# Sort on one core: four list buffers, the second feature product behind the next counting, and the square root of the next statistics ahead of the last features copy

## Chip, core and metric

The kernel runs on one core of a Trainium2 chip. The metric is the device time of one execution in microseconds: 3635.37 us, the median of three runs (3632.08 to 3639.43).

## What is computed

12500 nodes with 256 features each; 212500 edges (`src`, `dst`, `edge_weight`); they come in order of `dst`, while the sums go by `src`. Each node's features are normalised and multiplied by a weight matrix, each edge adds the product row of its `dst`, times its weight, to its `src`, and a mixture of 8 experts (top 2) follows.

```python
def _L0_gnn_ref(H, edge_index, edge_vals, W, b):
    HW = H @ W
    row, col = (edge_index[0], edge_index[1])
    msgs = edge_vals[:, None] * HW[col]
    AHW = jax.ops.segment_sum(msgs, row, num_segments=N_NODES)
    return AHW + b
...
x = x + _L0_gnn_ref(_layernorm(x, axis=-1), edge_index, edge_weight, L0_gnn_W, L0_gnn_b)
x = x + _L0_ffn_ref(_layernorm(x, axis=-1)[None], ...)[0]
```

## The kernel before

The program has two stages. The first sorts the edges into lists by node tile (98 tiles of 128 nodes) and, beside it, makes the rows `features` = norm(x) W in HBM. The second gathers those rows list by list (L573), sums them with one-hot matmuls (L1348), and runs the router and the experts. It starts once the last list has landed and SyncE has read the lists back (L384).

The sort is 32 rounds (`ROUNDS`) of 52 columns of 128 edges (`RC` = `BC` x `SUBS` = 13 x 4). The engines run their own instruction streams, in order, and meet at semaphores. Rounds 0 to 24 (`ROUNDS0` = 25) also carry feature work: four groups of 125 nodes a round. One round k goes like this.

VectorE (`sort_round`, L736 to L781): L740 multiplies the counts that TensorE has left in PSUM with the round's one-hot `eq4` (it waits for `s_before`); L675 makes the one-hot for round k+1; L745 reduces; L681 weights the one-hot of round k+1 into `ohp`, which TensorE's counting for k+1 needs (`s_ohp`); L749 to L770 make each edge's slot and the one-hots `oh`; L721 and L727 make the statistics of the round's nodes; L776 and L778 write `M`, after all placings of round k-1 (`s_main`); L733 and L734 finish the scales from ScalarE's square root (`s_std0`).

TensorE (`sort_round`, L1288 to L1301): `before(k + 1)` (L1249, L1251) counts for the next round in PSUM banks 0 to 3; then four placings (`place`, L1261, 13 matmuls each) into banks 4 and 5 in turn, from `oh` and `M`; behind placings 1 and 3 stand `transpose_x` (recorded at L1236) of the first and second half of the nodes, behind placings 2 and 4 `feature_product` (L1284, 8 fp32 matmuls) of the first and second half, which waits for ScalarE's copy of the transposes (`s_xT0`).

ScalarE (`sort_round`, L1141 to L1153): `norm0` (L1121, four instructions) normalises the nodes when VectorE's scales are there (`s_rs0`); then for each placing `lists_out` (L1102 to L1108: the list's place in HBM `list_at`, the list `listed`, the count, the room left), with `xT0_out` (L1129) behind lists 1 and 3 and `features_out` (L1137, and a DMA from ScalarE's queue) behind lists 2 and 4; then `std0(k + 1)` (L1113). `listed` and `list_at` have two buffers, one for each side (`h` = s % 2): even lists grow from a tile's far end, odd ones from its near end, so ScalarE's third list of a round waits for the landing of the first, the fourth for that of the second.

GpSimd (`append`, L521 to L536) writes each list to HBM with an indirect DMA (L527) when ScalarE has made it and the list before it on the same side has landed (a later list overwrites the unused end of the one before). SyncE loads x for round k+2 after `norm0` of round k and sends three blocks of zeros (512 KB each) to `expert_in` behind each load (L358, L361).

Of the kernel before, what the change touches and what calls it, by code (L numbers as in the profile page):

```python
# [6 lines left out]
f32 = mybir.dt.float32  # L7
bf16 = mybir.dt.bfloat16
i32 = mybir.dt.int32
ALU = mybir.AluOpType  # L10
ACT = mybir.ActivationFunctionType
# [35 lines left out]
def ceil_div(a, b):  # L47
    return -(-a // b)
# [28 lines left out]
def gnn_moe(nc, x, src, dst, edge_weight, gnn_W, gnn_b, gamma, beta, Wr, br, W1, b1_cols, W2, b2, out):  # L77
    P = 128
# [7 lines left out]
    TILES = ceil_div(N, P)  # L86
# [8 lines left out]
    BC, SUBS = 13, 4  # L95
    RC = BC * SUBS
    ROUNDS = ceil_div(COLS + 1, RC)
# [11 lines left out]
    SL = 40  # L109
# [41 lines left out]
    with ctx:  # L151
        def sb(name, shape, dt=f32):
            return ctx.enter_context(nc.sbuf_tensor(name, shape, dt))

        def sem(name):
            return ctx.enter_context(nc.semaphore(name))

        def sem2(name):
            return [sem(f"{name}{s}") for s in range(2)]
# [4 lines left out]
        edge_lists = nc.dram_tensor("edge_lists", [TILES * CAP, 2], f32, kind="Internal").ap()  # L164
# [38 lines left out]
        def in_pairs(z):  # L203
            return z.rearrange("p c (h f) -> p c h f", f=2)
        M_bf = M.rearrange("p c w -> p (c w)").bitcast(bf16).rearrange("p (c w) -> p c w", c=RC)
        words_f = [w.bitcast(f32) for w in (word0, word1)]
        listed = [sb(f"listed{s}", [P, 4 * SL], bf16) for s in range(2)]
        list_at = [sb(f"list_at{s}", [P, 1], i32) for s in range(2)]
        list_base = sb("list_base", [P, 2])
        room = [sb(f"room{s}", [P, 1]) for s in range(2)]  # L210
        counts = sb("counts", [P, ROUNDS * SUBS])
# [39 lines left out]
         s_room) = map(sem, (  # L251
             "s_ready s_eq4 s_ohp s_before s_prod s_word_f s_word s_digit_up s_digit s_slot_of s_oh s_at s_m1 s_m s_main s_lists "
             "s_room").split())
        s_list_st = sem2("s_list_st")

        s_over, s_over_ps, s_flag = map(sem, "s_over s_over_ps s_flag".split())
        (s_sums_zero, s_column, s_wide_T, s_same, s_column_ps, s_feat_ld, s_sum_ld, s_column_sum, s_column_st,
# [24 lines left out]
        def hold(engine, semaphore, value):  # L282

            engine.wait_ge(semaphore, value)
            engine.sem_inc(s_held, 1)
# [47 lines left out]
        def _(sp):  # L333
# [40 lines left out]
            for n in range(2 * ZPR * (ROUNDS0 // 2 - 1), zeroing):  # L374
                zero_slots(n)

            for s in range(2):
                sp.wait_ge(s_list_st[s], 16 * (ROUNDS * SUBS // 2))

            for s in range(2):  # L380
                sp.wait_ge(s_hw_st[s], 16 * ROUNDS0)
# [118 lines left out]
        def _(pool):  # L500
            q = nc.gpsimd
# [16 lines left out]
            pool.sem_inc(s_pool_const, 1)  # L518


            def append(n, h, first):  # L521

                hold(pool, s_lists, n + 1)
                if not first:

                    hold(pool, s_list_st[h], (n - h) * 8)
                q.indirect_dma_start(out=edge_lists, out_offset=bass.IndirectOffsetOnAxis(ap=list_at[h][0:TILES, 0:1], axis=0),  # L527
                                     in_=listed[h][0:TILES, :].bitcast(f32), in_offset=None,
                                     compute_op=ALU.bypass).then_inc(s_list_st[h], 16)

            pool.wait_ge(s_cleared, 16 * 3)
            for s in range(SUBS):
                append(s, s % 2, s < 2)
            with pool.Fori(1, ROUNDS) as i:
                for s in range(SUBS):
                    append(i * SUBS + s, s % 2, False)  # L536


            for s in range(2):
# [52 lines left out]
            for p in range(PAIRS):  # L592
                gather_tile(2 * p)
                ended = [i for i, (_, b) in enumerate(PARTS) if b == p - 1]
                for i in ended:
                    a, b = PARTS[i]
# [4 lines left out]
                for i in ended:  # L601
                    a, b = PARTS[i]
# [22 lines left out]
            last = len(PARTS) - 1  # L625
# [465 lines left out]
        def _(act):  # L1091
            a = nc.scalar
            act.wait_ge(s_zero, 1)

            def lists_out(n, h, first):

                act.wait_ge(s_main, n + 1)
                if not first:

                    act.wait_ge(s_room, n - 1)  # L1100
                    hold(act, s_list_st[h], (n - h) * 8)
                a.activation(list_at[h][0:TILES, :], room[h][0:TILES, :], ACT.Identity, scale=1.0 if h else -1.0,  # L1102
                             bias=list_base[0:TILES, h:h + 1])
                a.activation(listed[h][0:TILES, :].rearrange("p (s j f) -> p s j f", s=SL, j=2),
                             ps[0:TILES, 4 + h, 0:4 * SL].rearrange("p (j s f) -> p s j f", j=2, f=2),
                             ACT.Copy).then_inc(s_lists, 1)
                a.activation(counts[0:TILES, bass.ds(n, 1)], ps[0:TILES, 4 + h, 4 * SL + 1:4 * SL + 2], ACT.Copy)
                a.activation(room[h][0:TILES, :], ps[0:TILES, 4 + h, 4 * SL + 1:4 * SL + 2], ACT.Relu, scale=-1.0,  # L1108
                             bias=room[h][0:TILES, :]).then_inc(s_room, 1)

            def std0(i):
                act.wait_ge(s_var0, i + 1)
                a.activation(small0[0:R0, 32:36], small0[0:R0, 25:32:2], ACT.Sqrt, bias=eps[0:R0, :]).then_inc(s_std0, 1)  # L1113
# [11 lines left out]
            def xT0_out(m, h, first):  # L1125
                act.wait_ge(s_xT0_ps, m + 1)
                if not first:
                    act.wait_ge(s_hw_ps, m - 1)
                a.activation(xT0[h].rearrange("p a b -> p (a b)"), ps[:, 6, 0:T0 * R0], ACT.Copy).then_inc(s_xT0, 1)  # L1129

            def features_out(m, h, first):

                act.wait_ge(s_hw_ps, m + 1)
                if not first:

                    act.wait_ge(s_hw_st[h], (m - h) * 8)
                a.activation(hw_sb[h].rearrange("p t d -> p (t d)"), ps[0:R0, 7, :], ACT.Copy).then_inc(s_hw, 1)  # L1137
                act.wait_ge(s_hw, m + 1)
                act.dma_start(feat_rounds[:, bass.ds(m * 2, 2), :], hw_sb[h]).then_inc(s_hw_st[h], 16)

            def sort_round(k, par, first, feat, feat_next):  # L1141
                if feat:
                    norm0(k, par, first)
                for s in range(SUBS):
                    lists_out(k * SUBS + s, s % 2, first and s < 2)
                    if feat and (s + 1) % FQ == 0:
                        j = (s + 1) // FQ - 1
                        if j % 2 == 0:
                            xT0_out(k * 2 + j // 2, j // 2, first)
                        else:  # L1150
                            features_out(k * 2 + j // 2, j // 2, first)
                if feat_next:
                    std0(k + 1)  # L1153

            act.wait_ge(s_pool_const, 1)
            std0(0)
# [75 lines left out]
        def _(pe):  # L1232
# [8 lines left out]
            def before(k, first):  # L1241

                pe.wait_ge(s_ohp, k + 1)
                if not first:

                    pe.wait_ge(s_prod, k)
                for s in range(SUBS):
                    at = (s % PB) * BC * HB_
                    mm(ps[:, s // PB, at:at + BC * HB_], lower_bf[:, :], ohp[:, s * BC:(s + 1) * BC, :], start=True, stop=False)  # L1249
                    for c in range(BC - 1):  # L1250
                        last = mm(ps[:, s // PB, at + (c + 1) * HB_:at + BC * HB_].rearrange("p (c b) -> p c b", b=HB_),  # L1251
                                  ones_bf[:, :], ohp[:, s * BC + c, None, :].broadcast_to([P, BC - 1 - c, HB_]),
                                  start=False, stop=(c == BC - 2))
                    last.then_inc(s_before, 1)
# [21 lines left out]
            def feature_product(i, h):  # L1276

                pe.wait_ge(s_xT0, i * 2 + (h + 1))
                if not (isinstance(i, int) and i == 0 and h == 0):

                    pe.wait_ge(s_hw, i * 2 + h)
                for t in range(2):
                    for k in range(KD):
                        last = mm(ps[0:R0, 7, D * t:D * t + D], xT0[h][:, t * KD + k, :],  # L1284
                                  Wg[:, k, :], start=(k == 0), stop=(k == KD - 1))
                last.then_inc(s_hw_ps, 1)

            def sort_round(k, par, first, last, feat):  # L1288

                if not last:  # L1290
                    before(k + 1, False)
                pe.wait_ge(s_oh, k + 1)
                pe.wait_ge(s_m, k + 1)
                for s in range(SUBS):
                    place(k * SUBS + s, s, par, first and s < 2)
                    if feat and (s + 1) % FQ == 0:
                        j = (s + 1) // FQ - 1
                        if j % 2 == 0:
                            transpose_x(k, j // 2)
                        else:  # L1300
                            feature_product(k, j // 2)  # L1301

            pe.wait_ge(s_ready, 1)
            before(0, True)
            sort_round(0, 0, True, False, True)
            sort_round(1, 1, False, False, True)
            FP = ROUNDS0 // 2
# [4 lines left out]
            if ROUNDS > ROUNDS0 + 1:  # L1312
                sort_round(ROUNDS0, 1, False, False, False)
                with pe.Fori(FP + 1, ROUNDS // 2 - 1) as i:
                    sort_round(i * 2, 0, False, False, False)
                    sort_round(i * 2 + 1, 1, False, False, False)
                sort_round(ROUNDS - 2, 0, False, False, False)
            sort_round(ROUNDS - 1, 1, False, True, False)

            pe.wait_ge(s_hw, 2 * ROUNDS0)  # L1320
# [150 lines left out]
```

## Time and profile before

| | us |
|---|---|
| median of three runs | 3635.37 |
| the profiled execution | 3637.52 |
| its span on the core | 3635.8 |
| TensorE matmul busy | 2556.5 (70%) |
| GpSimd busy | 2363.3 (65%) |
| VectorE busy | 1691.1 (47%) |
| ScalarE busy | 620.3 (17%) |
| granted TensorE clock, mean | 0.838 |

The shares are means over two stages with different limits, so the change is to be read in the sort alone, by views cut to its stretch of time. A granted clock of 1.00 is 2.4 GHz, 0.50 is 1.2 GHz. In the waits, an engine's idle time is put down to what ended last; in the timeline it stands in brackets behind the instruction it precedes.

### The profile page before, as it was taken

What the parts mean: (1) busy time and instruction counts of PE and PEld (TensorE: products, weight loads), DVE (VectorE), ACT (ScalarE), POOL (GpSimd) and SP (SyncE); (2) the same over time, 40 slices, a digit from 0 to 9 for tenths busy, and PEclk for the clock granted to TensorE, in tenths of its full rate; (3) what the DMA queues carried; (4) which work ended last, traced back from release to release, by engine and by line L of the source; (5) the groups of instructions that cost most, each with busy time, mean ns of one, the idle gap of its engine ahead of it and who ended that gap; (6) DMA issues with size and microseconds to landing.
All of it is one profiled execution on the core that took longest, in us unless ns stands there. A gap on an engine that the chain in (4) does not pass through costs nothing.

```text
span 3635.8 us, 42167 instructions
## 1 busy us (share of the span) xinstructions
PE 2556.5 (70%) x13306; PEld 2181.9 (60%) x13306; DVE 1691.1 (47%) x4278; ACT 620.3 (17%) x1546; POOL 2363.3 (65%) x2396
## 2 busy tenths in 40 slices
PE   4888883444537777558888558987579885986763
PEld 3666673333426666447777447876468774875652
DVE  9888897333423444424444333444324443333233
ACT  1444431000001111101111111111112121121110
POOL 1333335777777777777777777777777777746346
PEclk8888887677768888779998779998789997998886
DMA  3444412333345565456665456565367654767776
GB/s 125 150 150 150 150 57 53 106 116 116 116 151 173 185 191 171 126 159 203 194 194 167 127 180 196 185 208 160 120 194 237 203 174 148 221 200 244 225 241 211
DMA packets 413580, 606.81 MB, mean 167 GB/s; under 512 B 66764, under 2 KB 315043, under 8 KB 413395
## 3 DMA queue, kind: packets, MB, share of 16 engines
q0 software_dynamic: 112288, 299.43, 27.7%
q1 hardware_dynamic: 250277, 255.65, 22.1%
q10 hardware_dynamic: 50830, 49.51, 4.0%
q8 instruction: 85, 1.39, 0.2%
q14 instruction: 100, 0.82, 0.1%
HBM read 461.01 MB, written 143.37 MB: 166 GB/s over the span
## 4 chain that ended last, share of the span: by engine, by line
POOL 55%; issue 20%; DMA 9%; PE 9%; DVE 4%; SPq 2%; ACT 1%; ACTq 0%; POOLq 0%; DVEq 0%
POOL U L573 49%; POOL expert_in L585 5%; DMA edge_lists<-listed,list_at 4%; DMA out<-U 4%; PE ps L1251 3%; PE ps L1284 2%; PE ps L1403 2%; PE ps L1261 1%; DMA U<-in_b_cols 1%; PE ps L1390 1%; DVE U L778 1%; PE ps L1249 0%; POOL U L613 0%; DMA U<-expert_in 0%; ACT U L1129 0%
## 5 line engine op out<-in xcount | busy, mean ns | idle before, releaser
L573 POOL DMA_INDIRECT U<-features,U x1862 | 1798.1, 966 | 573.5 <-issue 567.0
L1348 PE MATMUL ps<-U 128*128 128x256 f32 x3724 | 983.2, 429 | 717.5 <-DMA U<-features,U 717.4
L1348 PEld LDWEIGHTS ps<-U 128*128 128x128 f32 x3724 | 808.0, 219 | 880.6 <-DMA U<-features,U 692.4
L1403 PE MATMUL ps<-U 128*128 128x256 f32 x2240 | 530.0, 390 | 8.2 <-ACT U L1188 8.0
L1390 PE MATMUL ps<-U 128*128 128x256 f32 x2240 | 508.4, 379 | 2.8 <-DVE U L934 2.8
L881 DVE TENSOR_SCALAR U<-iota_row,U 128x128 f32<-128x128 f32 x1862 | 487.4, 361 | 15.3 <-PE ps L1348 14.2
L1403 PEld LDWEIGHTS ps<-U 128*128 128x128 f32 x2240 | 428.6, 197 | 71.7 <-ACT U L1188 12.4
L934 DVE COPY U<-ps 128x512 f32<-128x512 f32 x140 | 96.8, 691 | 800.0 <-PE ps L1236 799.9
L1390 PEld LDWEIGHTS ps<-U 128*128 128x128 f32 x2240 | 423.6, 189 | 65.7 <-DVE U L934 5.3
L527 POOL DMA_INDIRECT edge_lists<-listed,list_at x128 | 183.9, 1437 | 418.7 <-issue 340.8
L1188 ACT ACTIVATE U<-ps,U 128x256 f32<-128x256 f32 x560 | 235.2, 471 | 1200.1 <-PE ps L1390 1200.1
L613 POOL DMA_INDIRECT U<-expert_out,slot x196 | 187.9, 959 | 213.1 <-DVE U L1038 160.4
L941 DVE TENSOR_TENSOR U<-ps,U 128x512 f32<-128x512 f32 x140 | 96.8, 691 | 401.9 <-PE ps L1403 401.9
L585 POOL DMA_INDIRECT expert_in<-U,slot x196 | 191.7, 978 | 59.7 <-issue 59.7
L1236 PE MATMUL ps<-ident,U 128*128 128x128 f32 (+1 forms) x956 | 144.4, 282 | 99.5 <-DMA U<-in_b_cols 71.1
L1284 PE MATMUL ps<-Wg,U 128*125 128x256 f32 x400 | 134.5, 494 | 76.3 <-ACT U L1129 73.1
L1236 PEld LDWEIGHTS ps<-ident,U 128*128 128x128 f32 (+1 forms) x956 | 115.9, 148 | 117.9 <-DMA U<-in_b_cols 76.4
L1261 PE MATMUL ps<-U 128*98 128x162 bf16 x1664 | 151.2, 247 | 34.7 <-DVE U L778 27.8
L1261 PEld LDWEIGHTS ps<-U 128*98 128x98 bf16 x1664 | 140.1, 134 | 39.3 <-issue 35.3
L1284 PEld LDWEIGHTS ps<-Wg,U 128*125 128x125 f32 x400 | 92.8, 244 | 101.6 <-ACT U L1129 84.8
L1178 ACT ACTIVATE U<-ps 128x512 f32<-128x512 f32 x49 | 29.3, 599 | 701.3 <-PE ps L1236 701.3
L1251 PE MATMUL ps<-U,ones_bf 128*128 128x312 bf16 (+11 forms) x1536 | 147.4, 248 | 0.0
(161 smaller groups left out, 1760.8 us busy)
## 6 DMA issues: line engine op xcount, KB each, us to landing
U<-in_W SPq DMA_DIRECT2D x188, 512.0 KB, 4.2
expert_in<-zeros SPq DMA_DIRECT2D x70, 512.0 KB, 6.3
U<-expert_in SPq DMA_DIRECT2D x140, 256.0 KB
expert_out<-U ACTq DMA_DIRECT2D x140, 256.0 KB, 4.2
U<-features,U POOLq DMA_INDIRECT x1862
residual<-U SPq DMA_DIRECT2D x49, 256.0 KB, 5.0
U<-residual SPq DMA_DIRECT2D x49, 256.0 KB, 3.2
U<-in_x SPq DMA_DIRECT2D x25, 500.0 KB
```

The costliest lines, as they stand in the source:

```text
L573: q.indirect_dma_start(out=gathered[:, s * CPT + c, :], out_offset=None, in_=features[:, :], in_offset=bass.IndirectOffsetOnAxis(ap=src_ro ...
L585: q.indirect_dma_start(out=expert_in[:, :], out_offset=bass.IndirectOffsetOnAxis(ap=slot[0:n, 2 * j + t, k:k + 1], axis=0), in_=tok_ring[0 ...
L613: q.indirect_dma_start(out=y_ring[0:n, 4 * r + 2 * t + k, :], out_offset=None, in_=expert_out[0:G0[part_of(j) + 1] * GT, :], in_offset=bas ...
L881: last = v.tensor_scalar(onehot_w[:, s * CPT + c, :], iota_row[:, :], row_f[:, u:u + 1], edge_wf[:, u:u + 1], ALU.is_equal, ALU.mult)
L1188: a.activation(hT[:, k, :], ps[:, HB + k // 2, GT * (k % 2):GT * (k % 2) + GT], ACT.Gelu, bias=b1g[:, h, k:k + 1]).then_inc(s_h, 1)
L1236: return nc.tensor.transpose(out_, in_, ident[0:n, 0:n])
L1251: last = mm(ps[:, s // PB, at + (c + 1) * HB_:at + BC * HB_].rearrange("p (c b) -> p c b", b=HB_), ones_bf[:, :], ohp[:, s * BC + c, None, ...
L1261: last = mm(ps[0:TILES, 4 + s % 2, 0:2 * MW], oh[par][:, s * BC + c, :], M_bf[:, s * BC + c, :], start=(c == 0), stop=(c == BC - 1))
L1284: last = mm(ps[0:R0, 7, D * t:D * t + D], xT0[h][:, t * KD + k, :], Wg[:, k, :], start=(k == 0), stop=(k == KD - 1))
L1348: last = mm(ps[:, AGG + s, 0:D], onehot_w[:, s * CPT + c, :], gathered[:, s * CPT + c, :], start=(c == 0), stop=(c == CPT - 1))
L1390: last = mm(ps[:, HB + k // 2, GT * (k % 2):GT * (k % 2) + GT], W1g[:, KD * h + j, k * P:(k + 1) * P], xT[:, j, :], start=(j == 0), stop=( ...
L1403: last = mm(ps[:, YB, j * D:(j + 1) * D], hT[:, k, j * P:(j + 1) * P], W2g[:, KH * h + k, :], start=(k == 0), stop=(k == KH - 1))
```

## The change

`listed` and `list_at` get four buffers instead of two, each with its landing semaphore. ScalarE waits for the landing of the list four before; GpSimd waits for the landing of the list two before, on the same side, as it did. On TensorE the counting of rounds 0 and 1 is issued ahead of round 0, each round issues `before(k + 2)` behind its fourth placing instead of `before(k + 1)` ahead of its first, and the second `feature_product` of a round stands behind that counting. On ScalarE `std0(k + 1)` stands ahead of the second `features_out` of round k.

```diff
-        listed = [sb(f"listed{s}", [P, 4 * SL], bf16) for s in range(2)]
-        list_at = [sb(f"list_at{s}", [P, 1], i32) for s in range(2)]
+        LB = 4
+        listed = [sb(f"listed{s}", [P, 4 * SL], bf16) for s in range(LB)]
+        list_at = [sb(f"list_at{s}", [P, 1], i32) for s in range(LB)]
...
-        s_list_st = sem2("s_list_st")
+        s_list_st = [sem(f"s_list_st{s}") for s in range(LB)]
...
-            def append(n, h, first):
-
-                hold(pool, s_lists, n + 1)
-                if not first:
-
-                    hold(pool, s_list_st[h], (n - h) * 8)
...
+            def append(k, s):
+
+                b, same_side = s % LB, (s - 2) % LB
+                hold(pool, s_lists, k * SUBS + (s + 1))
+                if not (isinstance(k, int) and k == 0 and s < 2):
+
+                    hold(pool, s_list_st[same_side], k * (SUBS // LB * 16) + (s + 2) // LB * 16)
...
-            def lists_out(n, h, first):
-
+            def lists_out(k, s):
+
+                n, h, b = k * SUBS + s, s % 2, s % LB
                 act.wait_ge(s_main, n + 1)
-                if not first:
+                if not (isinstance(k, int) and n < 2):
 
                     act.wait_ge(s_room, n - 1)
-                    hold(act, s_list_st[h], (n - h) * 8)
...
+                if not (isinstance(k, int) and n < LB):
+
+                    hold(act, s_list_st[b], k * (SUBS // LB * 16) + s // LB * 16)
...
                         if j % 2 == 0:
                             xT0_out(k * 2 + j // 2, j // 2, first)
-                        else:
-                            features_out(k * 2 + j // 2, j // 2, first)
+                        elif j == 1:
+                            features_out(k * 2, 0, first)
                 if feat_next:
                     std0(k + 1)
+                if feat:
+                    features_out(k * 2 + 1, 1, first)
...
-                if not last:
-                    before(k + 1, False)
                 pe.wait_ge(s_oh, k + 1)
                 pe.wait_ge(s_m, k + 1)
...
                         if j % 2 == 0:
                             transpose_x(k, j // 2)
-                        else:
-                            feature_product(k, j // 2)
+                        elif j == 1:
+                            feature_product(k, 0)
+                if not last:
+                    before(k + 2, False)
+                if feat:
+                    feature_product(k, 1)
 
             pe.wait_ge(s_ready, 1)
             before(0, True)
+            before(1, False)
             sort_round(0, 0, True, False, True)
...
-                sort_round(ROUNDS - 2, 0, False, False, False)
+                sort_round(ROUNDS - 2, 0, False, True, False)
```

## Rows read from the trace of the kernel before

**Rows 1.** Busy time by stretch: start:end, length, each engine's busy time, clock, DMA

```profile
60.00:492.60 432.60, 354.17 (x3073) 301.86 (x3074) 368.74 (x553) 175.54 (x600) 135.74 (x96) 0.88 0.45 148
492.60:579.40 86.80, 63.04 (x648) 56.98 (x648) 82.37 (x79) 20.97 (x104) 36.85 (x24) 0.86 0.06 15
```

**Rows 2.** Waits, 60 to 493 us: who waited for whom, us, times, longest

```profile
ACT list_at L1102 <- DMA edge_lists<-listed,list_at: 89.2, 42, 3.9
...
PE ps L1284 <- ACT U L1129: 73.1, 25, 3.6
...
DVE U L740 <- PE ps L1251: 59.0, 23, 3.5
```

**Rows 3.** The chain that ended last, one round of it: start, us, what

```profile
298.25 6.19 DMA edge_lists<-listed,list_at
...
304.55 0.08 ACT list_at L1102
...
305.78 3.42 PE ps L1284 x8
...
313.42 0.98 PE ps L1261 x13
```

**Rows 4.** Timeline, VectorE's L740 alone: start, us, instruction, idle before it

```profile
60.00 1.56 DVE L740 TENSOR_TENSOR U<-ps,U 128x1352 f32<-128x1352 f32 x1
...
295.55 1.57 DVE L740 TENSOR_TENSOR U<-ps,U 128x1352 f32<-128x1352 f32 x1 [2.23 <-PE ps L1251]
...
313.45 1.57 DVE L740 TENSOR_TENSOR U<-ps,U 128x1352 f32<-128x1352 f32 x1 [2.27 <-PE ps L1251]
...
477.26 1.57 DVE L740 TENSOR_TENSOR U<-ps,U 128x1352 f32<-128x1352 f32 x1 [2.20 <-PE ps L1251]
492.63 1.56 DVE L740 TENSOR_TENSOR U<-ps,U 128x1352 f32<-128x1352 f32 x1
509.22 1.57 DVE L740 TENSOR_TENSOR U<-ps,U 128x1352 f32<-128x1352 f32 x1 [1.66 <-PE ps L1251]
```

**Rows 5.** Timeline of the round that begins at 295.55, all engines

```profile
296.31 0.59 PE L1236 MATMUL ps<-ident,U 125*128 125x125 f32 x4
...
299.27 0.86 DVE L681 TENSOR_TENSOR U<-U 128x1352 bf16<-128x1352 bf16 x1
...
301.17 1.10 PE L1261 MATMUL ps<-U 128*98 128x162 bf16 x13
...
304.58 0.38 DVE L727 BATCH_NORM_AGGREGATE small<-small 125x2 f32<-125x6 f32 x4
...
306.23 2.33 DVE L776 TENSOR_TENSOR U<-U 128x2080 f32<-128x2080 bf16 x1
...
309.24 0.60 ACT L1137 ACTIVATE U<-ps 125x512 f32<-125x512 f32 x1 [2.69 <-PE ps L1284]
...
310.48 0.30 ACT L1113 ACTIVATE small<-small,eps 125x4 f32<-125x4 f32 x1 [0.65 <-ACT U L1137]
...
311.30 2.08 ACT L1121 ACTIVATE U<-U,small 125x256 f32<-125x256 f32 x4 [0.52 <-DVE small L734]
```

**Rows 6.** The tensor edge_lists, 60 to 600 us: its DMAs, issue to landing

```profile
DMA to landing us min/median/max: 2.2/3.4/6.5
```

**Rows 7.** Timeline of TensorE at both clocks, and busy time by stretch (last row)

```profile
79.40 1.99 PE L1284 MATMUL ps<-Wg,U 128*125 128x256 f32 x8
...
87.28 3.44 PE L1284 MATMUL ps<-Wg,U 128*125 128x256 f32 x8 [3.59 <-ACT U L1129]
...
492.52 1.52 PE L1261 MATMUL ps<-U 128*98 128x162 bf16 x13 [1.91 <-issue]
...
494.87 1.10 PE L1236 MATMUL ps<-ident,U 125*128 125x125 f32 x4 [0.82 <-ACT U L1121]
...
495.76 1.96 PE L1261 MATMUL ps<-U 128*98 128x162 bf16 x13
...
87.00:90.00 3.00, 2.73 (x7) 2.15 (x8) 2.85 (x2) 0.92 (x5) 2.07 (x2) 0.50 0.38 127
```

More of the change, by code:

```diff
@@ L206, in gnn_moe @@
         words_f = [w.bitcast(f32) for w in (word0, word1)]
-        listed = [sb(f"listed{s}", [P, 4 * SL], bf16) for s in range(2)]
-        list_at = [sb(f"list_at{s}", [P, 1], i32) for s in range(2)]
+        LB = 4
+        listed = [sb(f"listed{s}", [P, 4 * SL], bf16) for s in range(LB)]
+        list_at = [sb(f"list_at{s}", [P, 1], i32) for s in range(LB)]
+        assert SUBS % LB == 0
         list_base = sb("list_base", [P, 2])
@@ L375, in _ @@
                 zero_slots(n)
-            for s in range(2):
-                sp.wait_ge(s_list_st[s], 16 * (ROUNDS * SUBS // 2))
+            for s in range(LB):
+                sp.wait_ge(s_list_st[s], 16 * (ROUNDS * SUBS // LB))
             for s in range(2):
@@ L518, in _ @@
             pool.sem_inc(s_pool_const, 1)
-            def append(n, h, first):
-                hold(pool, s_lists, n + 1)
-                if not first:
-                    hold(pool, s_list_st[h], (n - h) * 8)
-                q.indirect_dma_start(out=edge_lists, out_offset=bass.IndirectOffsetOnAxis(ap=list_at[h][0:TILES, 0:1], axis=0),
-                                     in_=listed[h][0:TILES, :].bitcast(f32), in_offset=None,
-                                     compute_op=ALU.bypass).then_inc(s_list_st[h], 16)
+            def append(k, s):
[3 more added lines that the diff above has]
+                    hold(pool, s_list_st[same_side], k * (SUBS // LB * 16) + (s + 2) // LB * 16)
+                q.indirect_dma_start(out=edge_lists, out_offset=bass.IndirectOffsetOnAxis(ap=list_at[b][0:TILES, 0:1], axis=0),
+                                     in_=listed[b][0:TILES, :].bitcast(f32), in_offset=None,
+                                     compute_op=ALU.bypass).then_inc(s_list_st[b], 16)
             pool.wait_ge(s_cleared, 16 * 3)
             for s in range(SUBS):
-                append(s, s % 2, s < 2)
+                append(0, s)
             with pool.Fori(1, ROUNDS) as i:
                 for s in range(SUBS):
-                    append(i * SUBS + s, s % 2, False)
+                    append(i, s)
             for s in range(2):
@@ L1093, in _ @@
             act.wait_ge(s_zero, 1)
-            def lists_out(n, h, first):
+            def lists_out(k, s):
+                n, h, b = k * SUBS + s, s % 2, s % LB
                 act.wait_ge(s_main, n + 1)
-                if not first:
+                if not (isinstance(k, int) and n < 2):
                     act.wait_ge(s_room, n - 1)
-                    hold(act, s_list_st[h], (n - h) * 8)
-                a.activation(list_at[h][0:TILES, :], room[h][0:TILES, :], ACT.Identity, scale=1.0 if h else -1.0,
+                if not (isinstance(k, int) and n < LB):
+                    hold(act, s_list_st[b], k * (SUBS // LB * 16) + s // LB * 16)
+                a.activation(list_at[b][0:TILES, :], room[h][0:TILES, :], ACT.Identity, scale=1.0 if h else -1.0,
                              bias=list_base[0:TILES, h:h + 1])
-                a.activation(listed[h][0:TILES, :].rearrange("p (s j f) -> p s j f", s=SL, j=2),
+                a.activation(listed[b][0:TILES, :].rearrange("p (s j f) -> p s j f", s=SL, j=2),
                              ps[0:TILES, 4 + h, 0:4 * SL].rearrange("p (j s f) -> p s j f", j=2, f=2),
@@ L1144, in sort_round @@
                 for s in range(SUBS):
-                    lists_out(k * SUBS + s, s % 2, first and s < 2)
+                    lists_out(k, s)
                     if feat and (s + 1) % FQ == 0:
```

## The prediction

> **What bounds the kernel now.** I read the busy time by stretch first [rows 1]. The span has two stages: the sort with the feature product, and behind it the edge sums with the experts. The diff touches only the first. Of that, 60 to 492.6 us are the rounds that carry feature work, 492.6 to 579.4 us the rounds without it. The second view is the waits of the feature rounds [rows 2]: VectorE stood idle 59.0 us in 23 waits for TensorE's counting (L1251), TensorE 73.1 us in 25 waits for ScalarE's copy of the transposes (L1129), and ScalarE 89.2 us in 42 waits for a list's landing. No single row says which of these ends last; the chain in order of time does [rows 3]. One period of it runs: list 0 leaves at 298.25 and lands 6.19 us later; only then may ScalarE overwrite its buffer with list 2 (304.55); behind that stands the copy of the second transposes (L1129); TensorE's second feature product waits for it (305.78, 3.42 us); behind that stands the counting for the next round (ends 313.42), and VectorE's product L740 waits for the counting. So a DMA's landing reaches VectorE through three in-order queues.
>
> The third view is VectorE's own line, L740 once a round [rows 4]. From 60.00 to 492.63 us are 24 rounds: 432.6 / 24 = 18.03 us each. One of them was undisturbed: 477.26 to 492.63 is 15.37 us with no wait at its end (its list DMAs met no other traffic). That is VectorE's floor, and the end of the last list passes its gain on one to one, since decode and gathers start from it.
>
> **The change, part by part.**
>
> *Counting two rounds ahead.* Written out, the order on TensorE is before: count 0, count 1, place 0, product 0, count 2, place 1. After: count 0, count 1, place 0, count 2, product 0, place 1. Counting is not earlier against any placing, and `before(k + 2)` waits for what VectorE makes in round k+1 just as it did. All that moves is the second feature product of each round: from ahead of the next counting to behind it. That takes ScalarE's copy and the 3.42 us product out of VectorE's way. No matmul is added or removed; product k now also waits for VectorE's weighting of round k+1, L681, which ends 4.6 us after that round's L740 (299.27 + 0.86 against 295.55, [rows 4, 5]), while TensorE is still placing; so nothing is charged.
>
> *Four list buffers.* ScalarE's wait for list 0 before writing list 2 goes (89.2 us in sum). It now waits for the list four back, a round old. The order of writes to HBM is kept by GpSimd, which waits for the same-side list before each append; it waits with nothing else in its queue. Two landings in a row per side and round: from GpSimd's start of list 0 to its landing 6.2 us [rows 3], and I allow 0.9 us from a landing to the next start: 2 x 7.1 = 14.2 us a round, below 15.4, so VectorE hides this chain. If both took the longest landing of the trace, 6.5 us [rows 6] and the issue's 1 us before it, it would be 16.8; but the median there is 3.4, and only a side's first list goes out into the burst of zeros and x, so I take it as hidden.
>
> *Square root ahead of the last features copy.* ScalarE's square root started behind that copy, at 310.48 [rows 5], and VectorE needs it at the end of its round. Now it stands ahead: worth 0 to 0.3 us a round, in the 15.4. What is queued behind its new wait for VectorE's variances is the features copy, its DMA and the next round's normalisation. The variances (L727) come 9.4 us after L740 (304.58 + 0.38) and the last list of a round leaves ScalarE at about that time, so I cost this wait at nothing. But the copy now stands in line right ahead of the normalisation, and that closes a new loop.
>
> *The new loop.* Normalisation, transposes, four placings, first product, counting, second product, features copy, next normalisation. Its length [rows 3, 5]: from the transposes (296.31) to the end of the fourth placing (301.17 + 1.10 = 302.27) 5.96, of which some 0.2 is a wait that goes; counting 309.20 to 313.42, 4.2; the second product 1.99 if it runs as fast as the first one does today [rows 7]; handover 0.1; from the copy's start to ScalarE's next instruction, its DMA issue between, 309.24 to 310.48, 1.2; normalisation 2.08; handover 0.1. Sum 5.8 + 4.2 + 2.0 + 0.1 + 1.2 + 2.1 + 0.1 = 15.5 us. That is a tie with VectorE's 15.4. A loop that is longer lags by its excess each round until VectorE's L776 must wait for the fourth placing. L776 starts 10.7 us after L740 (306.23) and the fourth placing would end at 0.4 + 2.1 + 5.8 = 8.3, so some 2 us of lag are free; after that the loop sets the period.
>
> **TensorE's clock** decides whether 15.5 holds. The second product took 3.44 us after 3.59 us of idle (granted 0.50, which is 1.2 GHz) and the loop's other products 1.99 at 2.4 GHz [rows 7]. The 3.6 us hole goes. But two small ones are left: between product and placing about 0.9 us, and between the first placing and the transposes, for which ScalarE needs 2.1 us, about 1.2. The only place in the trace that looks like this is at 490.6 to 494.9: idle 1.9, placing 1.52, idle 0.8; there the clock fell, and transposes took 1.10 for 0.59 and a placing 1.96 for 1.10. That is 1.4 us lost, and with half of the first product (3.44 less 1.99) 2.1; I take 1.7 us for a fall, between the two, and a fall in one round of four: +0.4 us a round.
>
> The Trainium skill ("TensorE: Matmul & The Clock Gate", section "A second HAM failure mode: psum-queue depth-cycling") tells of a kernel whose short idles between groups of matmuls made the clock swing between its two levels. By it the clock would go on falling each round though the long hole is gone; what that would give is the second rival. This trace agrees as far as the fall at 492 us goes.
>
> **The sum.** The profiled execution took 3637.5 us (span 3635.8), the median of three is 3635.4: 2 us apart, within the runs' spread, so differences read in the one are taken from the other. VectorE's floor: 24 x 15.4 = 369.6 for 432.6, that is -63.0. The round behind it (492.63 to 509.22) waited 1.7 us for the counting behind its product, which goes: -1.7. Rounds without features keep VectorE busy for 82.4 of 86.8 us already [rows 1], the rest being mostly that one wait: 0. The new loop: 24 x (15.5 + 0.4) - 2 = 379.6, so 10 more than the floor if every assumed fall happens and 0.4 if none does; I take 8. The tail behind the last placing and the second stage: 0, bounds -1 and +2. Sum -63 - 1.7 + 8 = -56.7: 3578.7, **3579 us**. Bounds of the unknown costs: -66 (no fall, the tail behind the last placing 1 us shorter) to -33 (a fall in three rounds of four: 24 x 16.8 - 2 = 401.2, -31.4 - 1.7).
>
> **The rivals.**
>
> 1. *VectorE or the new loop near it sets the period* (15.4 to 16.5 us a round): the forecast. For: the undisturbed round. Chance 0.79.
>
> 2. *The clock keeps falling once a round.* Loop 15.5 + 1.7 = 17.2; 24 x 17.2 - 2 = 410.8, -22 -1.7: 3612 us. For: the fall at 492 us. Against: the loop's other 12 us are gapless, and a slow stretch fills the hole ahead of it. Chance 0.10.
>
> 3. *Slower than before.* The new loop, with a fall in each round that lasts through the transposes (0.5), two placings (0.9 each) and the first product (1.45): 3.8 us lost, 19.3 us a round; 24 x 19.3 - 2 = 461.2, +28.6 - 1.7: 3662 us. It decides from a loop of 18.4 us, that is 2.9 us lost a round. For: the loop now holds the features copy and the normalisation with TensorE idle behind them. Against: TensorE works without a hole for 12 of its 15.5 us. Chance 0.03.
>
> 4. *The landing wait only changes its engine.* If shorter rounds crowd the DMA (busy share 0.45 now, 0.53 at 15.4 us) and two landings a round go over 6.8 us each from GpSimd's start, GpSimd's chain sets the period: at 7.2 us 16.1 a round, 24 x 0.7 = 17 us of the gain lost, 3588 us. Against: today only the first list of a side meets the full burst of zeros and x; the median is half of that. Chance 0.05.
>
> 5. *It doesn't do what it says.* Counting is not really earlier, so L740 goes on waiting if something other than the list's landing and the product stands ahead of the counting, as VectorE's weighting L681 would. For: the placings still wait for M, made last in a round. Against: the chain of [rows 3] names the landing and the product. The time would stay at 3635 us. Chance 0.03.
>
> **How the numbers follow.** Likeliest is case 1, 3579. Case 1 runs from 3571 (15.4 us) to 3595 (16.5 us: 24 x 16.5 - 2 = 394, -38.6 - 1.7), and some 5 us to either side for the rest of the kernel: the range 3565 to 3600 holds it and case 4, about 8 in 10; cases 2, 3 and 5 are left out. A measurement of this kernel can tell 0.2%, about 7 us, from no change. Faster by more: 0.94 (cases 1, 2, 4), same 0.03 (case 5), slower 0.03 (case 3).
>
> **What would show it.** Right: L740 starts 15.3 to 16 us apart between 60 and 430 us; its wait for L1251 gone; ScalarE's wait for a list's landing gone and POOL's own wait taking its place; the second product 1.99 us in most rounds and L1137 followed at once by L1121; the last list landing 57 us earlier; the part behind it as long as before. Wrong: L740 or L776 waiting for L1261, or VectorE's L733 waiting for L1113 (the loop sets the period); the granted clock at 0.88 or less over the feature rounds (case 2); POOL appends starting 16 us apart with VectorE idle (case 4); or the second stage giving some of it back.

## The result and the profile after

The changed kernel takes 3601.2 us (median of four runs, 3600.7 to 3602.1), the kernel before 3634.4 beside it: 0.9907 of it, 95% interval 0.989 to 0.9924. It is 33 us faster; 3579 us was forecast with a range from 3565 to 3600, so the direction was right and the size not: 57 us of gain were forecast.

Busy time by stretch of the changed kernel, columns as in [rows 1]. The rounds with features now end at 462 us and not at 493, so the stretches are cut differently.

```profile
60.00:400.00 340.00, 284.53 (x2575) 252.49 (x2576) 312.00 (x470) 144.18 (x508) 135.59 (x80) 0.90 0.49 160
```

The granted clock is 0.90; in the same stretch of the kernel before it was 0.87. The changed kernel's waits from 60 to 480 us, in the columns of [rows 2]:

```profile
ACT U L1143 <- PE ps L1292: 169.8, 49, 5.1
...
PE ps L1244 <- ACT U L1127: 65.9, 25, 3.2
...
POOL edge_lists L530 <- DMA edge_lists<-listed,list_at: 64.9, 20, 4.4
...
DVE U L779 <- PE ps L1269: 33.7, 23, 2.9
```

Line numbers moved by a few: L743 is the product L740 of before, L779 was L776, L1127 the normalisation (L1121), L1143 the features copy (L1137), L1244 the transposes, L1269 the placing, L1292 the feature product, L1259 the counting. VectorE's wait for the counting (59.0 us) is gone, and so is ScalarE's for a landing (89.2 us). In their place VectorE waits 33.7 us for a placing before L779, TensorE 65.9 us for the normalisation (0.3 before), and ScalarE 169.8 us for the feature product (92.6 before).

VectorE's L743, once a round, as in [rows 4]:

```profile
60.18 1.56 DVE L743 TENSOR_TENSOR U<-ps,U 128x1352 f32<-128x1352 f32 x1
...
294.54 1.57 DVE L743 TENSOR_TENSOR U<-ps,U 128x1352 f32<-128x1352 f32 x1
...
312.06 1.57 DVE L743 TENSOR_TENSOR U<-ps,U 128x1352 f32<-128x1352 f32 x1 [0.23 <-issue]
...
462.39 1.56 DVE L743 TENSOR_TENSOR U<-ps,U 128x1352 f32<-128x1352 f32 x1
478.97 1.56 DVE L743 TENSOR_TENSOR U<-ps,U 128x1352 f32<-128x1352 f32 x1
```

From 60.18 to 462.39 are the same 24 rounds: 402.2 / 24 = 16.76 us each, for 18.03 before, -30.4 us in all. The next round took 16.58 us, for 16.59. Then the first gather starts at 580.66 us, for 611.60: -30.9. The two profiled executions differ by 36.9 us, so 6.0 us of that lie in the second stage. The same program run again has its first gather at 580.66 too but a span of 3605.4 us, against 3598.9 here, so that stage varies by 6 us from run to run and nothing is read from it.

What bounds a round now stands in the chain that ended last, in order of time. Two rounds of it, one as most are and one of the few others:

```profile
299.46 0.64 PE ps L1244 x4
300.10 1.20 PE ps L1269 x13
301.29 3.17 PE ps L1292 x8
304.47 0.93 PE ps L1269 x13
305.40 0.43 PE ps L1244 x4
305.83 0.93 PE ps L1269 x13
...
310.98 1.84 PE ps L1292 x8
...
312.83 0.61 ACT U L1143
...
314.01 0.14 ACT U L1127
...
316.21 0.64 PE ps L1244 x4
```

```profile
350.29 0.64 PE ps L1244 x4
350.93 0.93 PE ps L1269 x13
351.86 1.81 PE ps L1292 x8
353.68 0.93 PE ps L1269 x13
...
363.70 0.14 ACT U L1127
...
365.91 0.47 PE ps L1244
```

It is the predicted new loop: transposes, placings, first product, counting, second product, features copy (L1143), normalisation (L1127), transposes. No DMA stands in it, in these rounds or in any other from 75 to 460 us. The second piece went round in 15.62 us, though ScalarE was 0.5 us late at the turn of its own loop (copy at 362.05, normalisation at 363.70; within the loop's body 312.83 and 314.01). The first took 16.75, and the difference is at its head: the first product took 3.17 us of the chain against 1.81, the placing before it 1.20 against 0.93. The timeline shows what TensorE did before that:

```profile
295.39 1.09 PE L1269 MATMUL ps<-U 128*98 128x162 bf16 x13
...
299.46 0.64 PE L1244 MATMUL ps<-ident,U 125*128 125x125 f32 x4 [2.98 <-ACT U L1127]
...
301.08 3.38 PE L1292 MATMUL ps<-Wg,U 128*125 128x256 f32 x8
```

One placing, then 2.98 us of idle until the normalisation is done, then transposes at full clock, and during the next placing the clock falls to 1.2 GHz for most of the first product (granted 0.53 from 301.3 to 304.2 us). From 75 us on that product took over 2.2 us in 21 of 24 rounds; the second product, 3.4 us in [rows 7], takes 1.97 now. The fall has moved from the second product to the first. Its length goes by steps: the product takes 2.71, 3.03, 2.87, 3.18, 3.02, 3.32 us and so on, every second round 0.1 to 0.15 us more, up to 3.66; two rounds later it is at full clock (1.98 us, the round of 15.62 us above), and the stepping starts again. Why it steps so is not shown.

### The profile page after: what moved, and what is told of

Read it like the earlier page. It is cut to its first block, busy times and chain, and to the rows that moved or that the text cites. A ratio compares the mean times of both kernels' runs of the same rounds, so it can differ in the third digit from the quotient of the medians.

```text
span 3598.9 us, 42151 instructions
## 1 busy us (share of the span) xinstructions
PE 2539.1 (71%) x13306; PEld 2183.7 (61%) x13306; DVE 1690.8 (47%) x4278; ACT 614.2 (17%) x1546; POOL 2379.6 (66%) x2396
## 4 chain that ended last, share of the span: by engine, by line
POOL 54%; issue 19%; PE 14%; DMA 5%; DVE 4%; SPq 2%; ACT 2%; ACTq 0%; DVEq 0%; POOLq 0%
POOL U L576 48%; POOL expert_in L588 5%; DMA out<-U 4%; PE ps L1292 3%; PE ps L1269 3%; PE ps L1259 2%; PE ps L1414 2%; PE ps L1401 1%; PE ps L1244 1%; ACT U L1127 1%; PE ps L1359 1%; DVE U L781 1%; DMA U<-expert_in 0%; POOL U L616 0%; PE ps L1257 0%
## 5 line engine op out<-in xcount | busy, mean ns | idle before, releaser
L884 DVE TENSOR_SCALAR U<-iota_row,U 128x128 f32<-128x128 f32 x1862 | 486.9, 361 | 13.7 <-PE ps L1359 12.6
L530 POOL DMA_INDIRECT edge_lists<-listed,list_at x128 | 201.2, 1572 | 370.4 <-issue 195.6
L1244 PE MATMUL ps<-ident,U 128*128 128x128 f32 (+1 forms) x956 | 147.0, 286 | 161.4 <-DMA U<-in_b_cols 67.4
L1244 PEld LDWEIGHTS ps<-ident,U 128*128 128x128 f32 (+1 forms) x956 | 116.2, 148 | 183.8 <-DMA U<-in_b_cols 72.7
L1269 PE MATMUL ps<-U 128*98 128x162 bf16 x1664 | 161.5, 258 | 31.7 <-DVE U L781 27.6
L1269 PEld LDWEIGHTS ps<-U 128*98 128x98 bf16 x1664 | 152.5, 142 | 39.1 <-issue 32.5
L1259 PE MATMUL ps<-U,ones_bf 128*128 128x312 bf16 (+11 forms) x1536 | 139.1, 240 | 0.0
L1259 PEld LDWEIGHTS ps<-U,ones_bf 128*128 128x128 bf16 x1536 | 122.0, 99 | 18.7
L929 DVE TENSOR_TENSOR logits<-ps,br_row 128x16 f32<-128x16 f32 x49 | 8.5, 174 | 247.4 <-PE ps L1379 247.2
```

The source lines that it names most:

```text
L884: last = v.tensor_scalar(onehot_w[:, s * CPT + c, :], iota_row[:, :], row_f[:, u:u + 1], edge_wf[:, u:u + 1], ALU.is_equal, ALU.mult)
L1244: return nc.tensor.transpose(out_, in_, ident[0:n, 0:n])
L1269: last = mm(ps[0:TILES, 4 + s % 2, 0:2 * MW], oh[par][:, s * BC + c, :], M_bf[:, s * BC + c, :], start=(c == 0), stop=(c == BC - 1))
```

## The experiments

The theory: in the changed kernel the loop through ScalarE sets the round; at 2.4 GHz it is as long as VectorE's floor, and what it has above that is the clock's fall in the hole at the normalisation. The rivals: GpSimd's chain of landings sets it, or TensorE's amount of work. "Us a round" is always from the starts of VectorE's product over the 24 rounds from 60 us on; the clock is that from 60 to 400 us.

| kernel | us a round | clock | time / before, interval |
|---|---|---|---|
| before | 18.03 | 0.87 | 1 |
| changed | 16.76 | 0.90 | 0.9907 (0.989 to 0.9924) |
| changed, again | 16.76 | 0.90 | 0.9900 (0.9882 to 0.9917) |
| four buffers alone | 16.09 | 0.93 | 0.9862 (0.9845 to 0.9878) |
| both moves, two buffers | 16.66 | 0.90 | 0.9897 (0.9881 to 0.9914) |
| changed, square root back | 17.63 | 0.88 | 0.9958 (0.9941 to 0.9974) |
| changed, hole filled (12) | 15.60 | 0.99 | 0.9826 (0.9808 to 0.9845) |
| changed, hole filled (4) | 15.59 | 1.00 | 0.983, one run |
| changed, 12 elsewhere | 17.35 | 0.95 | 0.996, one run |
| changed, normalisation first | 15.62 | 0.97 | 0.9838 (0.9815 to 0.9861) |
| the same, two buffers | 15.61 | 0.97 | 0.9829 (0.9812 to 0.9845) |
| four buffers, hole filled (12) | 15.61 | 0.99 | 0.9841 (0.9813 to 0.9869) |
| before, zeros behind the sort | 16.78 | 0.93 | only the sort is read |
| changed, zeros behind the sort | 16.73 | 0.90 | only the sort is read |

**Four buffers alone.** TensorE's and ScalarE's order as before the change:

```diff
-                        elif j == 1:
-                            feature_product(k, 0)
-                if not last:
-                    before(k + 2, False)
-                if feat:
-                    feature_product(k, 1)
+                        else:
+                            feature_product(k, j // 2)
```

(with `before(k + 1, False)` at the head of the round again, one counting ahead of round 0 in place of two, and the second `features_out` ahead of `std0`)

> Four list buffers alone; TensorE's and ScalarE's orders as before the change. Loop theory (in the changed kernel the loop normalisation, placings, counting, second product, features copy sets 16.8 us a round): without the moves that loop doesn't exist, VectorE waits at most some tenths for the counting, 15.5 to 16.1 us a round, 3575 to 3590 us, faster than the changed kernel. Rival, GpSimd's chain of two landings a round sets the period: it is the same here, 16.8 us a round, 3600 us.

3584.6 us, 16.09 a round. The buffers without the moves gain 51 us, more than the whole change's 33. That is what the loop theory expected; GpSimd's chain, the same here, would have left 16.8. This run also shows what the landing cost before: with ScalarE free of it, the second product waits 0.37 us and runs at full clock (1.99 us), and VectorE waits for the counting (L1257 here) 11.5 us in all between 60 and 430 us, and no longer 59.0 [rows 2]. The row of its waits:

```profile
DVE U L743 <- PE ps L1257: 11.5, 11, 1.6
```

The clock still falls here, at 0.93 in the mean: the first product took over 2.2 us in 10 of 24 rounds. Each of the 10 stands behind two smaller holes with a placing (L1267) between them, 0.9 to 2.6 us and 1.2 us:

```profile
253.67 1.13 PE L1267 MATMUL ps<-U 128*98 128x162 bf16 x13 [1.61 <-DVE U L781]
256.05 1.09 PE L1242 MATMUL ps<-ident,U 125*128 125x125 f32 x4 [1.25 <-ACT U L1127]
```

**Both moves, two buffers.** The kernel before with TensorE's and ScalarE's order of the changed one.

> The two moves without the buffers (two list buffers, waits as before the change). Loop theory: the landing of list 0 (6.2 us) is back in ScalarE's queue ahead of the second transposes' copy, but the counting no longer stands behind the product, so VectorE no longer waits for it; the second product starts about as late as before, and the loop grows by what the landing delays past the counting: 17 to 18.5 us a round, 3605 to 3640 us. If the moves were what gained, it would be near 3601.

3599.9 us, 16.66 a round: better than the 3605 to 3640 us that I expected, and the same as the changed kernel within the intervals. ScalarE again waits for landings, and it costs nothing; its waits from 60 to 460 us (old line numbers):

```profile
ACT list_at L1102 <- DMA edge_lists<-listed,list_at: 70.3, 37, 3.2
...
DVE U L776 <- PE ps L1263: 28.4, 21, 1.8
```

ScalarE's copy of the second transposes now has the whole counting (4.2 us) to be late in, since the second product stands behind it. So each part alone takes the landing off VectorE's path, and they don't add up; beside the moves the four buffers give nothing, and beside the buffers the moves cost 17 us.

**Square root back.** `std0(k + 1)` behind the second `features_out` again.

```diff
-                if feat_next:
-                    std0(k + 1)
                 if feat:
                     features_out(k * 2 + 1, 1, first)
+                if feat_next:
+                    std0(k + 1)
```

> The changed kernel with the square root back behind the second features copy. Loop theory: the square root (0.3 us) and VectorE's two small instructions (0.6 us) now follow the copy inside the loop, so it grows by 0.3 to 1.0 us a round: 3608 to 3625 us. If something else sets the period: 3601.

3621.0 us, 17.63 a round, 0.9 us more, as expected. VectorE now waits for the square root; the row is from its waits, 60 to 460 us:

```profile
DVE small L736 <- ACT small L1119: 41.0, 22, 2.8
```

So this small move is worth 20 us beside the other two. I put that down to the second product's move, which has put the copy at the end of the round; no run has the square root moved without it. Part of the 20 us is the clock: in this kernel it had fallen at the transposes, the placing or the first product in all 24 rounds from 75 us on, granted 0.88 for 0.90, and how much is which is not separated.

**The hole filled.** Matmuls into the bank that the transposes write next, behind the first placing:

```diff
+                    if feat and s == 0:
+                        if not first:
+                            pe.wait_ge(s_xT0, k * 2)
+                        keep_busy(12, 6)
```

`keep_busy(n, bank)` issues n matmuls of `ones_bf` with 256 columns of `ones_bf` and uses no result.

> The changed kernel plus 12 matmuls (256 columns, about 1.3 us at 2.4 GHz) behind the first placing of each round with features, where TensorE is idle for 2.5 to 3.0 us in wait for the normalisation; their result is written over by the transposes. Clock theory (the loop is 15.4 us at 2.4 GHz and loses 1.4 us a round because the clock falls in that hole): the granted clock rises from 0.90 to 0.97 or more, the first product takes 1.99 us in most rounds, 15.4 to 15.7 us a round, 3568 to 3578 us. Rival, TensorE's amount of work or GpSimd's chain bounds: no gain or a loss of up to 1.3 us a round, 3601 to 3632 us.

3572.6 us, 15.60 a round, clock 0.99. The same stretch of the timeline as above, now:

```profile
294.15 1.13 PE L1269 MATMUL ps<-U 128*98 128x162 bf16 x13 [1.45 <-DVE U L781]
295.12 1.47 PE L1276 MATMUL ps<-ones_bf 128*128 128x256 bf16 x12
296.44 0.65 PE L1244 MATMUL ps<-ident,U 125*128 125x125 f32 x4
...
297.86 1.98 PE L1298 MATMUL ps<-Wg,U 128*125 128x256 f32 x8
```

The first product takes 1.93 to 1.98 us in every round, and TensorE's first placing now waits for VectorE (L781) and not the other way round. With four of them in place of twelve:

> The changed kernel with 4 filling matmuls (about 0.4 us) in the hole and not 12. Clock theory: a smaller hole lets the clock fall in fewer rounds: granted clock between 0.90 and 0.99, 15.7 to 16.5 us a round, 3575 to 3595 us. If the clock theory is wrong and 12 helped for another reason, nothing says where this comes out.

The timeline of the same place with four:

```profile
294.92 0.60 PE L1276 MATMUL ps<-ones_bf 128*128 128x256 bf16 x4
296.25 0.65 PE L1244 MATMUL ps<-ident,U 125*128 125x125 f32 x4 [0.73 <-ACT U L1127]
```

Its busy time by stretch, columns as in [rows 1]:

```profile
60.00:400.00 340.00, 291.71 (x2898) 255.17 (x2899) 333.71 (x504) 157.73 (x549) 101.51 (x87) 1.00 0.54 175
```

15.59 us a round at clock 1.00, 3574.3 us in its one run: 0.6 us of matmuls does all that 1.5 does. I had expected only a part of it, 15.7 to 16.5.

**The same matmuls elsewhere,** behind the fourth placing:

```diff
+                if feat:
+                    pe.wait_ge(s_hw, k * 2 + 1)
+                    keep_busy(12, 7)
                 if not last:
                     before(k + 2, False)
```

> Control to the filled hole: the same 12 matmuls (1.3 us) in each round with features, but behind the fourth placing, where TensorE has no hole. Clock theory: the hole is left, the clock falls as in the changed kernel (granted 0.88 to 0.92), and the loop grows by up to the 1.3 us: 17.2 to 18.1 us a round, 3611 to 3632 us. If it were the mere presence of more matmul work that kept the clock up: 0.97 or more and 3575 to 3610 us.

3616.9 us in its one run, 17.35 a round. In the time of a round more matmul work alone does not help; the place does. But the clock, 0.95, is above the 0.88 to 0.92 that I expected: the first product was slow in 6 of 24 rounds and not in 21, behind the same hole of 2.5 to 3.0 us. In 4 more rounds the transposes and the placing were slow (1.09 and 1.96 us) and the product hardly. So the clock fell in 10 rounds here and in 22 of the changed kernel, counted alike.

```profile
218.77 0.64 PE L1244 MATMUL ps<-ident,U 125*128 125x125 f32 x4 [2.48 <-ACT U L1127]
220.18 1.98 PE L1298 MATMUL ps<-Wg,U 128*125 128x256 f32 x8
...
235.70 1.09 PE L1244 MATMUL ps<-ident,U 125*128 125x125 f32 x4 [2.97 <-ACT U L1127]
238.34 3.56 PE L1298 MATMUL ps<-Wg,U 128*125 128x256 f32 x8
```

So such a hole makes a fall possible and not certain. Why it came in nearly every round of the changed kernel and in fewer than half here stays open.

**Normalisation first.** The next round's `norm0` ahead of the second features copy, so that it no longer waits for the second product:

```diff
-                if feat:
-                    norm0(k, par, first)
                 for s in range(SUBS):
                     lists_out(k, s)
...
                 if feat_next:
                     std0(k + 1)
+                    norm0(k + 1, 1 - par, False)
                 if feat:
                     features_out(k * 2 + 1, 1, first)
...
             std0(0)
+            norm0(0, 0, True)
```

> The changed kernel with the next round's normalisation ahead of the second features copy on ScalarE. Loop theory: the normalisation no longer waits for the second product, so the loop through ScalarE is cut; what is left is TensorE's own sequence of 14 us and VectorE's 15.4, but the copy now delays list 0 and with it the first transposes' copy by 1.2 us, and the hole at the normalisation stays: 15.5 to 16.5 us a round, 3570 to 3595 us. If the loop theory is wrong and something else sets 16.8: 3601.

3574.7 us, 15.62 a round, clock 0.97. Nothing is added and the loop is gone; TensorE's hole at the transposes shrinks as well, to 1.2 us, since the normalisation starts as soon as VectorE's scales are there. So this run doesn't say how much of the gain is the cut loop and how much the clock:

```profile
294.35 0.16 DVE L737 SCALAR_TENSOR_TENSOR small<-small 125x4 f32<-125x4 f32 x1
294.63 2.07 ACT L1127 ACTIVATE U<-U,small 125x256 f32<-125x256 f32 x4 [5.16 <-DVE small L737]
...
296.84 0.64 PE L1244 MATMUL ps<-ident,U 125*128 125x125 f32 x4 [1.24 <-ACT U L1127]
```

**The same with two list buffers.**

> Normalisation ahead of the copy, both moves, and two list buffers as before the change. If the product's move alone takes the landing off VectorE's path (two buffers did as well as four in the second run): 15.6 us a round, 3570 to 3580 us. If the buffers are needed once the loop through ScalarE is cut: 16 us a round or more, 3583 us or more.

3574.4 us, 15.61 a round. The buffers are not needed here either; ScalarE waits 105.7 us for landings between 60 and 430 us with no loss.

**Four buffers alone, hole filled.**

> Four buffers alone (16.1 us a round in the first run, VectorE waiting 0.7 and 1.6 us in turn for the counting) plus the 12 filling matmuls behind the first placing. Clock theory: those waits come from falls in the hole at the normalisation; with it filled every round is at VectorE's floor, 15.4 to 15.6 us, 3566 to 3574 us. If the waits have another cause (the landings, GpSimd): 3580 us or more.

15.61 us a round. Three of its four runs took 3574.4, 3575.6 and 3577.5 us; the fourth took 5414.3 us, for a reason that nothing on record shows, and is left out of the ratio, 0.9841. The middle one of the three is 1.6 us over the upper end that I gave. The waits that the buffers alone left go with the hole, too.

**The zeros sent behind the sort.** In both kernels SyncE's zero blocks for `expert_in` go out behind the reading back of the lists; the second stage is then disturbed and only the sort is read.

> The kernel before, with the zeros of expert_in sent behind the sort and not during it (the second stage then starts against 37 MB of writes, so only the sort is to be read). If the landing of list 0 under that traffic (6.2 us from GpSimd's start) set the rounds of the kernel before: landings of about 3 us, the second product 3 us earlier, rounds of 15.4 to 16.2 us instead of 18.03. If the landing only happened to stand beside another bound: 17.5 to 18 us.

> The changed kernel with the zeros sent behind the sort (only the sort is to be read). Loop theory: landings don't stand in the loop, so the rounds stay at 16.6 to 16.9 us. Rival, GpSimd's chain of landings under that traffic sets 16.8: 15.4 to 15.8 us a round.

Before: 16.78 us a round for 18.03, between what the two readings expected (15.4 to 16.2, 17.5 to 18). From 129 us on most of its rounds come in pairs of some 18.1 and 15.75 us. The row of the product (L1282 here) is from a short one: the product waits 1.40 us and then runs at full clock, where it had waited over 3 us and run at half [rows 7]. The round ahead of that was a long one: a landing of 5.5 us stood in the chain that ended last, the product took 3.68 us of it, and VectorE waited 2.27 us for the counting (L1249 here), as in [rows 4]:

```profile
296.58 1.57 DVE L738 TENSOR_TENSOR U<-ps,U 128x1352 f32<-128x1352 f32 x1 [2.27 <-PE ps L1249]
...
304.69 1.99 PE L1282 MATMUL ps<-Wg,U 128*125 128x256 f32 x8 [1.40 <-ACT U L1127]
```

So without the zeros about half of VectorE's 2.4 us above its floor goes, by going in every second round. Changed: 16.73 us a round for 16.76, with half the DMA load (share 0.22 for 0.49). So GpSimd's chain of landings is not what sets the changed kernel's rounds.

**The changed kernel again,** on the same chip as the normalisation first with two buffers, the four matmuls and the changed kernel with the zeros late:

> The changed kernel once more, unedited, beside the three others of this job on one chip: 3598 to 3604 us, so that the differences to the normalisation ahead and to four buffers alone don't rest on different chips.

3603.3 us, 16.76 a round. The five kernels at 3572 to 3577 us are 27 to 31 us ahead of it; none of the five can be told from the others.

## Why the prediction was wrong

*The order on TensorE.* Right: counting was not earlier, only the second product moved, VectorE's wait for L1251 went.

*The buffers and the landing.* Right that the landing leaves the path and that GpSimd's chain stays hidden (rival 4 falls: 16.73 against 16.76 without the zeros). Unsaid, and the larger point: the product's move takes the landing off the path by itself, so the two parts pay for the same wait twice.

*The square root.* I priced it at 0 to 0.3 us a round. In place it is worth 0.9, clock included; I take the cause to be that in the new order the copy ahead of it is the end of the loop. The trace of before could not show that; my own new loop could have.

*VectorE's floor.* 15.4 forecast, 15.6 measured in every kernel that reaches it. Its rounds alternate between 15.5 and 15.8, with 0.24 us of "issue" ahead of L743 at the turn of its loop. I had read the floor from one round that has no such turn and is the last with features, which is some 0.1 us shorter (15.33) than the others without a turn. 24 x 0.2 = 5 us.

*The new loop.* Right in its members, and near in length: 15.5 us at full clock against 15.62 in the undisturbed round, of which 0.5 is ScalarE's turn, a term that the sum did not have.

*The step that failed* is the clock: "I take such a fall in one round of four: +0.4 us a round". The first product was slow in 21 of 24 rounds, and the round came to 16.76, 1.2 us over the 15.6 that it has with the hole filled: 24 x 1.2 = 28 us, where I had put 8. That was rival 2 (3612 us, chance 0.10), with a fall costing some 1.3 us (28 / 21) and not 1.7. Its sign, a clock of 0.88 or less, did not show: the second product no longer ran slow, and the mean was 0.90. The prediction's own outer bound, a fall in three rounds of four, gave 3602 us and was nearer than the forecast; the range stopped at 3600. Two errors fed the step. I saw two small holes of 0.9 and 1.2 us with a placing between them. As the loop lags, M is there when the second product ends, the placing follows at once, and the idle is one piece of 2.5 to 3.0 us, little less than the 3.6 us that I called the reason for today's falls. Two holes would not have been safe either: in the run of four buffers alone the first product was slow behind two holes in 10 rounds of 24, and in one of these they were 0.87 and 1.24 us, just the pair that I had foreseen. And I gave a repeated event a chance per round as if rounds were drawn apart, though a fall comes in round after round and its length steps regularly. Behind the idle of 1.9 and 0.8 us at 492 us, the only place like it, the clock had fallen; that was one case out of one, and I priced it at one in four.

The Trainium skill ("TensorE: Matmul & The Clock Gate", section "A second HAM failure mode: psum-queue depth-cycling") tells of a kernel whose short idles between groups of matmuls made the clock swing between its two levels. The runs agree in the outcome: a granted clock of 0.90 in place of 0.99, and 28 us.

*The round behind the features.* -1.7 forecast, 0 measured: it is still held by the placings, which lag (L779 waited 2.9 us in it). With the hole filled it took 13.7 us for 16.6.

Sum: -63 - 1.7 + 8 was forecast; measured in the profiled executions -30.4 for the 24 rounds, 0 for the next, -0.7 from there to the first gather, +0.2 ahead of the rounds, and -6.0 in the second stage, as large as its scatter.

## What to carry to other kernels

Two edits that take the same wait off the path don't add up: try each alone, here the smaller one gave 51 us and both together 33. When an instruction is moved out of one engine's way, walk round the loop that it now closes, and ask where the engine with the gated clock idles in it; a hole of 2.5 to 3 us can cost the slow clock behind it as well, and so could two of 1.6 and 1.2 us here. Try to cut such a loop by order first (the normalisation ahead of the copy, which gained some 27 us and adds nothing) before adding work that keeps the engine busy.

## What the runs showed of the hardware

The granted clock went from 0.90 to 1.00 for 0.6 us of added matmuls a round, no less than for 1.5 us, and the kernel was 29 us faster with more work in it than without (3574.3 against 3603.3 us on the same chip). The same 12 matmuls at a place without a hole also raised the mean, to 0.95, while the round grew by 0.6 us. The clock need not have fallen by the end of an idle stretch to fall for it: in the round shown, after 2.98 us of idle, the transposes still ran at full clock (0.64 us) and most of the first product at half; in other rounds of the same kernel the transposes were slow already (1.09 us).
